# Weighted values of attention in four 32-column tiles, sums by products with ones, steps taken in twos

## The chip, the cores and the metric

One Trainium2 chip with two dies of four cores; the program runs on all 8 cores, one launch, no traffic between them. Cores 2b and 2b+1 share batch element b: each owns 2048 of its 4096 tokens. The time is in device microseconds (us) of the slowest core.

Engines: PE (TensorE: weight load, then a matmul that streams up to 512 columns past the loaded weights), ACT (ScalarE), DVE (VectorE), POOL (GpSimd), SP (SyncE, which issues transfers). They wait for each other by semaphores only. PSUM, into which PE writes, has eight banks of 128 partitions x 512 fp32.

## The reference

One transformer layer in fp32: attention of 16 heads of 64 channels without a mask, then a mixture of experts. The change is in attention.

```python
x = L0_attn_x                               # (4, 4096, 1024)
xn = _layernorm(x)
qkv = einsum('bld,ed->ble', xn, w_qkv) + b_qkv
q, k, v = split(qkv)                        # 16 heads of 64
attn = softmax(einsum('blhc,bmhc->bhlm', q, k) / 32)      # 4096 x 4096 for each head
heads = einsum('bhlm,bmhc->blhc', attn, v)
x = x + einsum('bld,ed->ble', heads, w_o) + b_o + xn
...                                         # then: layernorm, router (top 2 of 8), experts, a shared expert
```

## The kernel before

**Stages.** Projection of the first head pair (0 to 171 us); attention (171 to 1430); output projection, second norm and router (to about 1535); shared expert (to about 1885); experts (to the end).

**Attention.** A loop over 1024 steps `g`. Eight pairs of heads `p`, 128 steps ("ticks") each; four blocks `P` of a pair, one for each 512 query columns; 32 steps `j` of a block, one for each 128 keys. A step is:

- `scores(g)`: two products on PE with 64 contraction rows each, one for each head, in the upper and lower half of the array (`tile_position` row 0 and row 64), into banks 0 and 1, or 2 and 3 of PSUM. They are issued one step ahead and wait until the exponential of two steps back has read these banks.
- one exponential on ACT over 128 x 1024, from PSUM into one of three buffers `PT`, in bf16. It waits (semaphore `pv`) until the weighted product of three steps back has read its buffer.
- `weighted(g)`: two products on PE, one for each head, 128 contraction rows, 65 weight columns (64 channels of V and a column of ones, whose result is the sum of the exponentials), into partitions 0 to 64 of bank 4 and of bank 5, added up over the 32 steps of the block.

**A block's end.** DVE copies both results out (`copies`: four copies) and releases banks 4 and 5 (`cp`); then it splits the row of sums into two bf16 parts (`sums_high`, `sums_low`), PE spreads them over 128 partitions by two products with `sel` in a borrowed bank 6 or 7 (`spread`), DVE takes that out (`sums`), inverts it in halves (`inverse`) and multiplies (`scaled`), which gives `HDS`. PE does no weighted products at j = 1, and those of j = 0 and 1 together at j = 2; there they wait for `cp`.

**Filling work.** Between the steps PE does the projections of the next pair in quanta (`unit_pe`; `UNITS`, with "q", "k", "v" units of 8 quanta, "s" and "g" for the sampled scores that guard the exponential; in the last pair part of the output projection). A quantum is one product of 512 columns, or two of 256. `quota(p, tick)` spreads a pair's quanta evenly over ticks 8 to 126. Units write to banks 6 and 7 in turn; DVE takes them out (`evac`), PE waits for that in `claim`. The order on each engine is the program's order; nothing else reorders it.

**Beside that** POOL casts the weights of the experts to bf16 by transfers of 1 MB (`cast_expert`), and loads each pair's projection weights, and SP loads `SW` from the last pair on.

Of the kernel before, what the change touches and what calls it, by code (L numbers as in the profile page):

```python
# [8 lines left out]
F32 = mybir.dt.float32  # L9
# [18 lines left out]
NCONST = 12  # L28
FILL0, FILL1 = 8, 127


def pair_units(p):

    q = [("q", s, 8) for s in range(4)]
    sg = [("s", i, 3 if p < 6 else 2) for i in range(8)] + [("g", 0, 3), ("g", 1, 3)]
# [18 lines left out]

def quota(p, tick):

    if tick < FILL0:
        return 0
    return min(QEND[p][-1], -(-(tick - FILL0 + 1) * QEND[p][-1] // (FILL1 - FILL0)))


def done_tick(p, k):
    t = FILL0
    while quota(p, t) < QEND[p][k]:
        t += 1
    return t
# [3 lines left out]


def unit_no(p, kind, i):
    return UNO[p][UNITS[p].index(next(x for x in UNITS[p] if x[:2] == (kind, i)))]


def borrow(P):


    p, t = divmod(P + 1, 4)
    if p == 8:  # L80
        return 5, UTOT
    if t == 0:
        return 5, UNO[p][0]
    best = None
    for tick in range(32 * t + 5, 32 * t + 17):
        k = next((i for i in range(len(UNITS[p])) if DT[p][i] >= tick), None)
        if k is None or UNITS[p][k][0] in "sgw":
            continue
        room = min(tick - (DT[p][k - 1] if k else FILL0 - 1), DT[p][k] - tick)
        if best is None or room > best[0]:  # L90
            best = (room, tick, UNO[p][k] + 1)
    return best[1:] if best else (32 * t + 5, UTOT)


BORROW = [borrow(_P) for _P in range(32)]
LENT = {_n: _P for _P, (_k, _n) in enumerate(BORROW)}

# [5 lines left out]
def declare(nc, E):  # L103
# [8 lines left out]
    E["d_sel"] = nc.dram_tensor("sel", [128, 2, 128], BF16, kind="ExternalInput")  # L112
# [11 lines left out]
def memory(nc, E):  # L124
# [30 lines left out]
    sb("sel", [128, 2, 128], BF16, 5376)  # L155

    sb("PT", [128, 3, 1024], BF16, 5984)
# [5 lines left out]
    sb("VA0", [128, 32, 260], BF16, kf + 81920)  # L163
# [4 lines left out]
    sb("VA1", [128, 32, 260], BF16, kf + 128768)  # L168
# [3 lines left out]
    sb("RL", [128, 512], F32, kf + 159744)  # L172
    sb("LR", [128, 2, 512], BF16, kf + 161792)
# [51 lines left out]
def semaphores(nc, S):  # L225
    for s in ("const", "idb", "wv", "st", "xn", "tp", "ted", "tea", "k0", "k0e", "v0", "v0e",
# [167 lines left out]
def samples_pe(nc, E, n, i):  # L394

    TE = nc.tensor
    K = E[f"KP{n % 2}"]
    TE.matmul(E["PS"][:, 6, :], K[0:64, 512 * i:512 * i + 128], E["QSAMP"][0:64, :],
              start=True, stop=True, tile_position=(0, 0))
    return TE.matmul(E["PS"][:, 7, :], K[64:128, 512 * i:512 * i + 128], E["QSAMP"][64:128, :],  # L400
                     start=True, stop=True, tile_position=(64, 0))
# [10 lines left out]
def proj_act(nc, E, S):  # L412
# [30 lines left out]
    def values(n):  # L443
        AC.wait_ge(S["v0"], n + 1)
        AC.activation(E["VA0"][:, 2 * n:2 * n + 2, :].rearrange("p c (h e) -> p c h e", e=65)[
            :, :, :, 0:64], PS[:, 4 + n % 2, :].rearrange("p (c h e) -> p c h e", c=2, e=64),
            AF.Copy).then_inc(S["v0e"], 1)
# [20 lines left out]
def proj_dve(nc, E, S):  # L468
# [31 lines left out]
    for m in range(2):  # L500
        VE.memset(E[f"VA{m}"].rearrange("p c (h e) -> p c h e", e=65)[:, :, :, 64], 1.0)
# [66 lines left out]
def unit_pe(nc, E, S, p):  # L568
# [72 lines left out]
def project(nc, E, ps, t, j, h, done):  # L641
# [6 lines left out]
    TE.matmul(ps, E["onesb"][0:32, :], E["LR"][0:32, h, :], start=False,  # L648
# [1087 lines left out]
```

## Time and profile before

| | us |
|---|---|
| three runs of the kernel | 2833.57, 2845.95, 2992.64 (median 2845.95) |
| the profiled execution's own time | 2849.32 |
| its span, slowest core (7) | 2847.8 |
| spans of the cores 0 to 3 | 2809.2 to 2817.4 |
| spans of the cores 4 to 7 | 2824.2 to 2847.8 |

The span reaches from the first instruction of a core to its last; the time is 1.5 us more. PE's busy time counts a matmul from its start to its end, and matmuls overlap, so work on PE is read from the distance between starts.

### The profile page before, as it was taken

The numbers are of one execution on the slowest core, as the hardware profiler recorded it, in microseconds if no ns is written. First come the engines' busy times: TensorE is split into PE (matmuls) and PEld (weight loads), VectorE is DVE, ScalarE is ACT, GpSimd is POOL, SyncE is SP. The second block draws the span as 40 slices with busy tenths as digits, with TensorE's granted clock in tenths as the row PEclk, the third lists the DMA queues.
The fourth block names the chain that finished last, engine by engine and source line by source line (L and its number), as shares of the span: only waits on it lengthen the run. The fifth ranks groups of instructions, "written<-read, shape, count | busy, mean of one in ns | idle before, by whom it ended". The sixth has DMA issues, their size and how long they took to land.

```text
span 2847.8 us, 39913 instructions; the slowest of 8 cores (2809.2 to 2847.8 us)
## 1 busy us (share of the span) xinstructions
PE 2640.4 (93%) x13361; PEld 1124.9 (40%) x13361; DVE 955.7 (34%) x1604; ACT 1395.3 (49%) x1451; POOL 406.9 (14%) x446
## 2 busy tenths in 40 slices
PE   4679999999999999999989999899979979999998
PEld 2423333333333333222246444344434434444444
DVE  5423434344343434343466322122212212211221
ACT  4558888888898888999933111001111111111111
POOL 0000000000000000000000000014423323332341
PEclk9789999999999999999989999999989989988899
DMA  9856765646546366655044001982592493672226
GB/s 210 173 104 112 114 109 85 116 74 104 104 67 112 60 119 109 114 107 192 8 166 183 5 1 28 304 266 35 129 292 34 106 308 41 164 231 50 34 35 210
DMA packets 95951, 342.74 MB, mean 120 GB/s; under 512 B 50432, under 2 KB 55072, under 8 KB 83520
## 3 DMA queue, kind: packets, MB, share of 16 engines
q0 software_dynamic: 71008, 265.67, 44.6%
q1 hardware_dynamic: 18368, 65.74, 6.8%
q10 hardware_dynamic: 6384, 8.79, 1.2%
q8 instruction: 119, 1.95, 0.3%
q14 instruction: 72, 0.59, 0.1%
HBM read 803.80 MB, written 161.48 MB: 339 GB/s over the span
## 4 chain that ended last, share of the span: by engine, by line
PE 80%; DMA 9%; DVE 5%; DVEq 2%; issue 2%; ACT 1%; SPq 1%; POOL 0%; ACTq 0%; POOLq 0%
PE PS L681 19%; PE PS L666 10%; PE PS L1550 9%; PE PS L1535 9%; PE PS L1560 9%; PE PS L1030 7%; DMA XBG<-x2s,TOKW 5%; PE PS L586 5%; PE PS L600 2%; PE PS L1073 2%; DMA XT<-x_kv 2%; PE PS L645 2%; DVEq L778 1%; DMA out<-YB 1%; PE PS L1529 1%
## 5 line engine op out<-in xcount | busy, mean ns | idle before, releaser
L739 ACT ACTIVATE PT<-PS,NEGG 128x1024 bf16<-128x1024 f32 x1024 | 1109.5, 1117 | 168.0 <-PE PS L668 107.6
L681 PE MATMUL PS<-PT,VA 128*65 128x512 bf16 x2048 | 638.1, 393 | 42.5 <-DVE RL L772 42.5
L1607 ACT ACTIVATE SILH<-PS 128x512 bf16<-128x512 f32 x156 | 93.1, 597 | 876.2 <-PE PS L1550 836.0
L666 PE MATMUL PS<-QP,KP 64*128 64x512 bf16 x1024 | 395.6, 386 | 8.5 <-ACT PT L739 5.6
L668 PE MATMUL PS<-QP,KP 64*128 64x512 bf16 x1024 | 397.0, 388 | 0.0
L1550 PE MATMUL PS<-W13S,XBT 128*128 128x512 bf16 x1248 | 310.9, 394 | 0.0
L1560 PE MATMUL PS<-W13S,XBT 128*128 128x512 bf16 x1248 | 304.7, 388 | 0.0
L1535 PE MATMUL PS<-W2S,HTB 128*128 128x512 bf16 x1248 | 291.2, 388 | 0.0
L1636 DVE TENSOR_TENSOR SILH<-PS,SILH 128x512 bf16<-128x512 f32 x156 | 107.9, 692 | 468.4 <-PE PS L1560 365.1
L681 PEld LDWEIGHTS PS<-PT,VA 128*65 128x65 bf16 x2048 | 148.9, 110 | 287.3 <-issue 286.3
L666 PEld LDWEIGHTS PS<-QP,KP 64*128 64x128 bf16 x1024 | 94.7, 93 | 353.0 <-issue 351.6
L1030 PE MATMUL PS<-XL2T,SW 128*128 128x512 bf16 x1024 | 222.8, 379 | 2.6 <-DVE HT L1167 2.6
L586 PE MATMUL PS<-XH,WKQ 128*128 128x512 bf16 x672 | 219.6, 379 | 0.0
L1423 POOL DMA_INDIRECT W13S<-w13b,IDX x156 | 156.4, 1002 | 397.4 <-PE PS L1030 153.7
L1550 PEld LDWEIGHTS PS<-W13S,XBT 128*128 128x128 bf16 x1248 | 124.4, 101 | 149.2 <-issue 35.6
L1535 PEld LDWEIGHTS PS<-W2S,HTB 128*128 128x128 bf16 x1248 | 122.5, 99 | 144.5 <-issue 27.7
L1560 PEld LDWEIGHTS PS<-W13S,XBT 128*128 128x128 bf16 x1248 | 119.5, 100 | 125.7 <-issue 24.7
L1626 DVE COPY HTB<-PS 128x512 bf16<-128x512 bf16 x156 | 66.3, 425 | 267.0 <-PE PS L1529 252.8
L1030 PEld LDWEIGHTS PS<-XL2T,SW 128*128 128x128 bf16 x1024 | 99.9, 98 | 122.3 <-issue 4.0
L1107 ACT ACTIVATE TH<-PS 128x512 bf16<-128x512 f32 x64 | 38.2, 597 | 185.1 <-PE PS L1030 185.1
L1073 PE MATMUL PS<-SW,HT 128*128 128x512 bf16 x512 | 114.6, 387 | 11.7 <-DVE YB L1210 11.1
L600 PE MATMUL PS<-WVP,XH 128*128 128x256 bf16 x768 | 123.3, 273 | 0.0
(169 smaller groups left out, 2153.9 us busy)
## 6 DMA issues: line engine op xcount, KB each, us to landing
w13b<-w13f POOLq DMA_DIRECT2D x64, 1024.0 KB, 8.9
w2b<-w2f POOLq DMA_DIRECT2D x32, 1024.0 KB, 8.9
XT<-x_kv SPq DMA_DIRECT2D x32, 512.0 KB, 11.9
wsb<-wsf POOLq DMA_DIRECT2D x14, 1024.0 KB, 9.8
SW<-wsb SPq DMA_DIRECT2D x14, 1024.0 KB, 15.6
XY<-x_kv SPq DMA_DIRECT2D x16, 512.0 KB, 5.0
yscr<-XY SPq DMA_DIRECT2D x16, 512.0 KB, 4.9
x2s<-XL SPq DMA_DIRECT2D x16, 512.0 KB, 3.1
```

The source lines that it names most:

```text
L586: mm = TE.matmul(unit_bank(E, u), E["WKQ"][:, n % 2, 1 if kind == "q" else 0, dc, :], E["XH"][:, dc, 512 * i:512 * i + 512], start=(dc == ...
L600: mm = TE.matmul(unit_bank(E, u)[:, 256 * e:256 * e + 256], E["XH"][:, dc, o:o + 128], E["WVP"][:, m % 2, dc, :], start=(dc == 0), stop=(d ...
L666: TE.matmul(PS[:, b, :], K[0:64, 128 * j:128 * j + 128], Q[0:64, 512 * t:512 * t + 512], start=True, stop=True, tile_position=(0, 0))
L668: TE.matmul(PS[:, b + 1, :], K[64:128, 128 * j:128 * j + 128], Q[64:128, 512 * t:512 * t + 512], start=True, stop=True, tile_position=(64, ...
L681: mm = TE.matmul(PS[0:65, 4 + a, :], V[:, j, o:o + 65], E["PT"][:, g % 3, 512 * a:512 * a + 512], start=(j == 0), stop=(j == 31))
L739: AC.activation(E["PT"][:, g % 3, :], PS[:, 2 * (g % 2):2 * (g % 2) + 2, :].rearrange("p a q -> p (a q)"), AF.Exp, bias=E["NEGG"][:, P:P + ...
L1030: mm = TE.matmul(PS[:, (2 * i + k) % 4, :], W[:, dc, k, o:o + 128], E[f"XL2T{t}"][:, dc, :], start=(dc == 0), stop=(dc == 7))
L1073: mm = TE.matmul(PS[:, second_bank(q), :], E[f"HT{t}"][:, hc, 128 * j:128 * j + 128], SW[:, r, o:o + 512], start=(hc == 0), stop=(hc == 15))
L1423: GP.indirect_dma_start(out=E[f"W13S{s}{c}"].rearrange("p a k h -> p (a k h)"), out_offset=None, in_=w13[c], in_offset=off(ap=E["IDX"][:, ...
L1535: mm = TE.matmul(PS[:, 4 + h, :], E["HTB"][:, hc, :], E[f"W2S{n % 2}{h}"][:, hc, :], start=(hc == 0), stop=(hc == 15))
L1550: mm = TE.matmul(PS[:, g % 2, :], E["XBT"][:, dc, :], E[f"W13S{s}{c}"][:, dc, 0, :], start=(dc == 0), stop=(dc == 7))
L1560: mm = TE.matmul(PS[:, 2 + g % 2, :], E["XBT"][:, dc, :], E[f"W13S{s}{c}"][:, dc, 1, :], start=(dc == 0), stop=(dc == 7))
```

## The change

`weighted` now handles two steps `g` and `g+1` at once: four tiles of 32 columns each (two for each head, `tile_position` column 0, 32, 64, 96), all with 128 contraction rows and into bank 4, first for `g`, then for `g+1`; then four products with 32 columns of ones into bank 5, one for each head and step (heads 0, 0, 1, 1 by steps `g`, `g+1`), which give the sums on 32 partitions each. 12 products replace 4. `V` loses its columns of ones. `PT` has five buffers. At a block's end DVE does two copies of 128 partitions, four additions of 32 partitions (`sums`), and `inverse` and `scaled` as before; `spread`, `sums_high`, `sums_low`, `sel` and the borrowed bank are gone. Filling work is issued at j = 1, 2, 5, 7, ... 31 only (`share`), never in a step that issues weighted products; the last "s" unit has 6 quanta. The product with ones that adds the bias in the output projection (`project`) takes 128 rows instead of 32. The part of the last block (`sums`, `inverse`, `scaled` of block 31) stands ahead of the output projection in DVE's order instead of inside it.

On PE, in the middle of the first pair, where the filling work is L586 (before) and L569 (after): one step in a row of scores (L666, L668), weighted products (L681) and quanta, before:

```order
L586 MATMUL PS<-XH,WKQ 128x512
L666 MATMUL PS<-QP_72,KP_77 128x512
L668 MATMUL PS<-QP_72,KP_77 128x512
L681 MATMUL PS<-PT,VA_76 65x512 x2
L586 MATMUL PS<-XH,WKQ 128x512 x2
L666 MATMUL PS<-QP_72,KP_77 128x512
L668 MATMUL PS<-QP_72,KP_77 128x512
L681 MATMUL PS<-PT,VA_76 65x512 x2
L586 MATMUL PS<-XH,WKQ 128x512 x2
```

After (L388 is scores, both heads; L662 the eight products with V; L668 the four with ones):

```order
L668 MATMUL PS<-PT,onesb 32x512 x4
L388 MATMUL PS<-QP_70,KP_75 128x512 x2
L569 MATMUL PS<-XH,WKQ 128x512 x3
L388 MATMUL PS<-QP_70,KP_75 128x512 x2
L662 MATMUL PS<-PT,VA_74 32x512 x8
L668 MATMUL PS<-PT,onesb 32x512 x4
L388 MATMUL PS<-QP_70,KP_75 128x512 x2
L569 MATMUL PS<-XH,WKQ 128x512 x3
L388 MATMUL PS<-QP_70,KP_75 128x512 x2
```

What moved: the weighted products of two steps stand together, and the quanta of two steps stand together in the other step.

On PE at the start of the second block of the first pair, j = 1 and j = 2, before (L600 and L583 are quanta too, of a "v" unit, two products each; the row of four L681 is j = 2, with the weighted products of j = 0 and j = 1):

```order
L666 MATMUL PS<-QP_72,KP_77 128x512
L668 MATMUL PS<-QP_72,KP_77 128x512
L600 MATMUL PS<-WVP,XH 128x256 x4
L666 MATMUL PS<-QP_72,KP_77 128x512
L668 MATMUL PS<-QP_72,KP_77 128x512
L681 MATMUL PS<-PT,VA_76 65x512 x4
L600 MATMUL PS<-WVP,XH 128x256 x4
```

After, j = 1 to j = 4; the first L662 below is j = 3:

```order
L388 MATMUL PS<-QP_70,KP_75 128x512 x2
L569 MATMUL PS<-XH,WKQ 128x512 x3
L388 MATMUL PS<-QP_70,KP_75 128x512 x2
L569 MATMUL PS<-XH,WKQ 128x512 x3
L388 MATMUL PS<-QP_70,KP_75 128x512 x2
L662 MATMUL PS<-PT,VA_74 32x512 x8
L668 MATMUL PS<-PT,onesb 32x512 x4
L388 MATMUL PS<-QP_70,KP_75 128x512 x2
L662 MATMUL PS<-PT,VA_74 32x512 x8
L668 MATMUL PS<-PT,onesb 32x512 x4
L388 MATMUL PS<-QP_70,KP_75 128x512 x2
```

What moved: the first weighted products of a block stand one step later, behind two steps that carry six quanta instead of one that carries two.

```diff
-NCONST = 12
-FILL0, FILL1 = 8, 127
+NCONST = 11
+NPT = 5
...
+def share(p, tick):
+
+    j = tick % 32
+    if tick < (10 if p == 7 else 1) or tick > 125:
+        return 0
+    return int(j in (1, 2) or j > 4 and j % 2 == 1)
...
+    return -(-SHARE[p][tick] * QEND[p][-1] // SHARE[p][-1])
...
+def both_heads(TE, PS, b, K, k, Q, q):
+
+    for a in range(2):
+        mm = TE.matmul(PS[:, b + a, :], K[64 * a:64 * a + 64, k:k + 128],
+                       Q[64 * a:64 * a + 64, q:q + 512], start=True, stop=True,
+                       tile_position=(64 * a, 0))
+    return mm
...
-    TE.matmul(ps, E["onesb"][0:32, :], E["LR"][0:32, h, :], start=False,
+    TE.matmul(ps, E["onesb"][:], E["LR"][:, h, :], start=False,
...
     def weighted(g):
+
         P, j = divmod(g, 32)
         p = P // 4
         V = E[f"VA{p // 2 % 2}"]
-        TE.wait_ge(S["exp"], g + 1)
-        for a in range(2):
-            if j == 0 and P >= 1:
-                TE.wait_ge(S["cp"], 2 * P - 1 + a)
-            o = 65 * (2 * (p % 2) + a)
-            mm = TE.matmul(PS[0:65, 4 + a, :], V[:, j, o:o + 65],
-                           E["PT"][:, g % 3, 512 * a:512 * a + 512],
-                           start=(j == 0), stop=(j == 31))
-        mm.then_inc(S["pv"], 1)
...
+        TE.wait_ge(S["exp"], g + 2)
+        if j == 0 and P >= 1:
+            TE.wait_ge(S["cp"], P)
+        for d in range(2):
+            for c in range(4):
+                o = 128 * (p % 2) + 32 * c
+                mm = TE.matmul(PS[32 * c:32 * c + 32, 4, :], V[:, j + d, o:o + 32],
+                               E["PT"][:, (g + d) % NPT, 512 * (c // 2):512 * (c // 2) + 512],
+                               start=(j + d == 0), stop=(j + d == 31),
+                               tile_position=(0, 32 * c))
+        for c in range(4):
+            a, d = divmod(c, 2)
+            mm = TE.matmul(PS[32 * c:32 * c + 32, 5, :], E["onesb"][:, 0:32],
+                           E["PT"][:, (g + d) % NPT, 512 * a:512 * a + 512],
+                           start=(j == 0), stop=(j == 30), tile_position=(0, 32 * c))
+        mm.then_inc(S["pv"], 2)
...
-        if j == 0:
-            if g > 0:
-                weighted(g - 1)
-        elif j == 2:
+        if j == 3:
+            weighted(g - 3)
+        elif j % 2 == 0 and j != 2 and g > 0:
             weighted(g - 2)
-            weighted(g - 1)
-        elif j != 1:
-            weighted(g - 1)
-        if g >= 32 and tick == BORROW[g // 32 - 1][0]:
-            spread(g // 32 - 1)
...
-        if g >= 3:
-            AC.wait_ge(S["pv"], g - 2)
+        if g >= NPT:
+            AC.wait_ge(S["pv"], g - NPT + 1)
...
+        VE.tensor_copy(E["CP"][:], PS[:, 4, :])
+        VE.tensor_copy(E["RL"][:], PS[:, 5, :]).then_inc(S["cp"], 1)
+
+    def sums(a):
+        if a == 0:
+            VE.drain()
+        for c in range(2):
+            o = 64 * a + 32 * c
+            VE.tensor_tensor(out=E["RZ"][o:o + 32, :], in0=E["RL"][64 * a:64 * a + 32, :],
+                             in1=E["RL"][64 * a + 32:64 * a + 64, :], op=ALU.add)
...
+            if j in (2, 3):
+                sums(j - 2)
+            if j in (5, 7):
+                inverse(j // 2 - 2)
+            if j == 9:
                 scaled(P - 1)
...
     copies(31)
-    sums_high(31)
-    sums_low(31)
+    sums(0)
+    sums(1)
+    inverse(0)
+    inverse(1)
+    scaled(31)
```

## Rows read from the trace of the kernel before

**Rows 1.** the page: the span, and busy us (share) xinstructions of each engine

```profile
span 2847.8 us, 39913 instructions; the slowest of 8 cores (2809.2 to 2847.8 us)
...
PE 2640.4 (93%) x13361; PEld 1124.9 (40%) x13361; DVE 955.7 (34%) x1604; ACT 1395.3 (49%) x1451; POOL 406.9 (14%) x446
```

**Rows 2.** windows of core 7: stretch, us, busy us (xinstructions) by engine

```profile
core 7: us, PE busy (x) PEld busy (x) DVE busy (x) ACT busy (x) POOL busy (x), PEclk, DMA share, GB/s
...
171.00:331.00 160.00, 153.50 (x763) 54.25 (x759) 56.57 (x74) 139.66 (x129) 9.70 (x18) 0.98 0.64 109
...
1277.00:1430.00 153.00, 144.90 (x634) 42.52 (x634) 61.04 (x89) 139.93 (x131) 0.00 (x0) 1.00 0.28 101
1430.00:1535.00 105.00, 95.34 (x532) 56.81 (x531) 78.56 (x197) 32.58 (x43) 0.00 (x0) 0.92 0.52 181
```

**Rows 3.** lines, 171.2 to 1430.6 us: count | busy us, mean ns | idle before

```profile
L739 ACT ACTIVATE PT<-PS,NEGG 128x1024 bf16<-128x1024 f32 x1024 | 1109.5, 1117 | 168.0 <-PE PS L668 107.6 <-PE PS L681 54.0 <-issue 1.5
L681 PE MATMUL PS<-PT,VA 128*65 128x512 bf16 x2048 | 638.1, 393 | 42.5 <-DVE RL L772 42.5
...
L798 DVE RECIPROCAL RL<-RL 128x256 f32<-128x256 f32 x62 | 104.6, 1726 | 2.9
...
L536 DVE TENSOR_REDUCE CM<-PS 128x8 f32<-128x1024 f32 x56 | 68.5, 1224 | 35.7 <-PE PS L400 35.7
```

**Rows 4.** timeline of PE, a dense stretch: start us, duration us, what

```profile
684.22 0.39 PE L666 MATMUL PS<-QP,KP 64*128 64x512 bf16 x1
684.22 0.39 PE L668 MATMUL PS<-QP,KP 64*128 64x512 bf16 x1
684.53 0.62 PE L681 MATMUL PS<-PT,VA 128*65 128x512 bf16 x2
684.99 0.59 PE L586 MATMUL PS<-XH,WKQ 128*128 128x512 bf16 x2
685.52 0.39 PE L666 MATMUL PS<-QP,KP 64*128 64x512 bf16 x1
...
686.61 0.39 PE L666 MATMUL PS<-QP,KP 64*128 64x512 bf16 x1
```

**Rows 5.** timeline of ScalarE, a stretch of steps without filling work

```profile
1328.21 17.18 ACT L739 ACTIVATE PT<-PS,NEGG 128x1024 bf16<-128x1024 f32 x17 [0.61 <-PE PS L668]
```

**Rows 6.** timelines of VectorE and ScalarE at the end of a block

```profile
652.39 0.68 DVE L771 COPY CP<-PS 64x512 f32<-64x512 f32 x1 [2.57 <-PE PS L681]
...
654.51 0.69 DVE L772 COPY RL<-PS 1x512 f32<-1x512 f32 x1
...
656.04 1.11 ACT L739 ACTIVATE PT<-PS,NEGG 128x1024 bf16<-128x1024 f32 x1 [1.89 <-PE PS L681]
```

**Rows 7.** timeline of PE: four transposes ahead of products of 512 columns

```profile
2199.81 0.39 PE L1529 MATMUL PS<-identb,SILH 128*128 128x128 bf16 x4
2200.03 1.89 PE L1560 MATMUL PS<-W13S,XBT 128*128 128x512 bf16 x8
```

**Rows 8.** timeline of PE: a product with 32 weight columns, then scores

```profile
1300.02 0.39 PE L625 MATMUL PS<-SW,BVL 128*32 128x512 bf16 x1
1300.34 0.39 PE L666 MATMUL PS<-QP,KP 64*128 64x512 bf16 x1
```

**Rows 9.** timeline of PE behind the last step of attention

```profile
1430.16 1.89 PE L645 MATMUL PS<-SW,HDS 128*128 128x512 bf16 x8
1431.98 0.39 PE L648 MATMUL PS<-LR,onesb 32*128 32x512 bf16 x1
1432.30 1.90 PE L645 MATMUL PS<-SW,HDS 128*128 128x512 bf16 x8
...
1437.64 1.94 PE L1006 MATMUL PS<-identf,XL 128*128 128x128 f32 x8 [3.12 <-DVE RL L772]
1439.37 3.62 PE L645 MATMUL PS<-SW,HDS 128*128 128x512 bf16 x8
```

**Rows 10.** source L300, POOL's last casting transfers: durations ns, first to last us

```profile
L300 POOL DMA_DIRECT2D w2b<-w2f x32: 491/491/613, 931.7 to 1260.6; - x32
```

More of the change, by code:

```diff
@@ L27 @@
 CF_REV, CF_IOTA, CF_PID, CF_RB = 0, 8, 48, 49
-NCONST = 12
-FILL0, FILL1 = 8, 127
+NCONST = 11
+NPT = 5
 def pair_units(p):
     q = [("q", s, 8) for s in range(4)]
-    sg = [("s", i, 3 if p < 6 else 2) for i in range(8)] + [("g", 0, 3), ("g", 1, 3)]
+    sg = [("s", i, 3 if i < 7 else 6) for i in range(8)] + [("g", 0, 3), ("g", 1, 3)]
     if p < 6:
@@ L52 @@
         for _p in range(8)]
+def share(p, tick):
[3 more added lines that the diff above has]
+    return int(j in (1, 2) or j > 4 and j % 2 == 1)
+SHARE = [[sum(share(_p, _t) for _t in range(_tick + 1)) for _tick in range(128)]
+         for _p in range(8)]
 def quota(p, tick):
-    if tick < FILL0:
+    if tick < 0:
         return 0
-    return min(QEND[p][-1], -(-(tick - FILL0 + 1) * QEND[p][-1] // (FILL1 - FILL0)))
+    return -(-SHARE[p][tick] * QEND[p][-1] // SHARE[p][-1])
 def done_tick(p, k):
-    t = FILL0
+    t = 0
     while quota(p, t) < QEND[p][k]:
@@ L69 @@
 DT = [[done_tick(_p, _k) for _k in range(len(UNITS[_p]))] for _p in range(8)]
[L72 to L96, printed above, removed]
 def blk(n):
@@ L172, in memory @@
     sb("RL", [128, 512], F32, kf + 159744)
+    sb("RZ", [128, 512], F32, kf + 124928)
     sb("LR", [128, 2, 512], BF16, kf + 161792)
@@ L723, in attn_pe @@
                 pass
-    weighted(1023)
-    post_pe(nc, E, S, spread)
+    weighted(1022)
+    post_pe(nc, E, S)
 def attn_act(nc, E, S):
@@ L797, in inverse @@
             VE.drain()
-        VE.reciprocal(E["RL"][:, 256 * half:256 * half + 256],
-                      E["RL"][:, 256 * half:256 * half + 256])
+        VE.reciprocal(E["RZ"][:, 256 * half:256 * half + 256],
+                      E["RZ"][:, 256 * half:256 * half + 256])
     def scaled(P):
@@ L902, in attn_dve @@
                 evac(p, kind, i, u)
-    post_dve(nc, E, S, copies, sums_high, sums_low, sums, inverse, scaled)
+    post_dve(nc, E, S, copies, sums, inverse, scaled)
 def evac_o(nc, E, S, t, j, h, ps, done):
@@ L1133, in post_act, with post_dve @@
                      in_=y3[k][:, 512 * h:512 * h + 512]).then_inc(S["yb"][q % 4], 16)
-def post_dve(nc, E, S, copies, sums_high, sums_low, sums, inverse, scaled):
+def post_dve(nc, E, S, copies, sums, inverse, scaled):
     VE = nc.vector
@@ L1177, in post_dve @@
             out_unit(t + 1, j, 1)
-            if k == 1:
-                sums(31)
-                inverse(0)
-                inverse(1)
-                scaled(31)
             columns(k)
@@ L1693 @@
     cf[:, CF_RB:CF_RB + 8] = np.asarray(L0_ffn_rb, dtype=np.float32)
-    sel = np.zeros((128, 2, 128), dtype=ml_dtypes.bfloat16)
-    for a in range(2):
-        sel[64, a, 64 * a:64 * a + 64] = 1
-        sel[96, a, 64 * a:64 * a + 64] = 1
     wT = np.ascontiguousarray(w_qkv.T)
```

97 lines of the change are left out of this document (17 added, 80 removed), and 4 rows, old and new, of the table at.

## The prediction

> **What bounds the kernel now.** I read the page first: the span is 2847.8 us and PE is busy for 93% of it [rows 1]. Then the windows, for the stage that the change touches: attention is 171 to 1430 us, its first pair takes 160 us with PE busy 153.5 and ACT 139.7, its last 153 us with 144.9 and 139.9 [rows 2]. Busy shares that near each other don't say who sets the pace, so I went on to single steps. The lines show the exponential 1024 times at 1117 ns, with ACT idle 168 us in all, most of it until the scores (L668, 107.6) or a weighted product (54.0) [rows 3]: ACT waits for PE. The timeline of a dense stretch gives PE's step in starts [rows 4]:
> - Both score products start together (684.22). The weighted products follow 0.31 us later, although a full product lasts only 0.216 (eight products in 1.89 us with the last one 0.38 long: (1.89 - 0.38) / 7 [rows 9]). So scores to weighted costs 0.216 plus a change of 0.10 between array layouts.
> - The two weighted products merge to 0.62, so the second starts 0.24 after the first, and the quanta 0.22 after that (684.99). Two quanta reach the next scores at 685.52: 0.216 + 0.31, again a change of 0.10.
> - A step is then 0.32 + 0.24 + 0.216n + 0.31, n the quanta: 1.30 with two (684.22 to 685.52) and 1.09 with one (to 686.61). Exactly: 0.873 + 0.216n.
>
> ACT's own floor shows where steps carry no quanta: 17 exponentials in 17.18 us, (17.18 - 1.11) / 16 = 1.00 us each [rows 5]. Dense steps carry 1.6 quanta on average, 1.23 us: PE is the bound there, by 0.2 us a step. At a block's end PE and ACT stand still: DVE's first copy starts at 652.39, the fourth (starting at 654.51, 0.69 long) ends at 655.2, and ACT gets its next exponential at 656.04 after 1.89 us idle [rows 6].
>
> As a check on this reading, a middle pair before: 94 dense steps with 160 quanta, 94 x 0.873 + 160 x 0.216 = 116.6; 34 steps at ACT's floor, 34; four block ends at the 1.9 of ACT's idle time, 7.6; three spreads of two products, 1.3. Sum 159.5 us, beside 160 read [rows 2].
>
> **Weighted products.** Two steps now take three groups of four 32-column tiles. If the four tiles of a group stream at once, a group costs one product, 0.216. The trace has no product in column tiles. Its nearest row is the score pair: two tiles in different rows of the array, same start [rows 4]; a product of 32 columns in the full array costs 0.32 up to the next scores like any other [rows 8], so narrowness alone gains nothing. If they overlap, a step with weighted products costs 0.32 + 0.216 + 0.216 + 0.31 = 1.063 + x, and a step with n quanta 0.415 + 0.216n, 1.063 for three. There are still four changes of layout in two steps. For x: with 65 columns the second product came 0.026 late (0.242 instead of 0.216), which I read as the load of these 65 columns behind a change of layout; four loads of 32 are 128 columns, 0.05, and the offsets between tiles, which the score pair shows to be under 0.01, add 0.01. I take x = 0.06. The lowest x is -0.10 (a change of layout that costs nothing here), the highest with overlap 0.06 + 2 x 0.05 = 0.16 (each group shows its loads); without overlap it is 9 x 0.216 = 1.94.
>
> Can the sequencer feed this? Two steps are 12 products and 12 loads in 0.65 us, 27 ns each. Four transposes with their loads went in 2200.03 - 2199.81 = 0.22 us, 27 ns each [rows 7]. It just fits, and the steps around are sparser.
>
> "TensorE: Matmul & The Clock Gate" of the Trainium skill (Part 3, Packing small matmuls) gives for three column tiles of 512 columns a measured gain of 2.38 times and a span of one product plus 4 ns a tile. By that, no run shown, the group costs 0.228 and x is about 0.04: the sum would be 7 us lower.
>
> **Pairs 0 to 5.** The 160 quanta of q, k, v lie in ticks 1 to 103: 52 steps with weighted products, 52 x 1.123 = 58.4; 52 slots, 52 x 0.415 + 160 x 0.216 = 56.1. Two neighbours average 1.10, above ACT's 1.00, so PE still sets the pace: 114.5 us. The 24 ticks left hold samples and guards, at the floor: 24. Sum 138.5, six pairs 831.
> **Pairs 6 and 7.** In pair 6, 96 quanta in 94 ticks: 47 x 1.123 + 47 x 0.415 + 20.7 = 93.0, below ACT's 94: the floor decides, 129 with a little for pieces of three quanta. Pair 7 has 124 quanta of which 20 are empty: 128.5.
> **Block ends.** DVE now makes two copies, 2 x 0.69, and the first weighted products of a block come two steps and a scores later: 2 x 1.06 + 0.32 = 2.4 us after the last ones, of which 0.2 pass until these end, against 1.4 of copies and 0.1 of waits. That hides it by 0.8 us; without the cover it would be at most 1.9 again at 32 ends, 61 us. The five buffers let ACT run on meanwhile. The new additions (4 x 0.69, as a copy of 512 columns), two inversions (1.73 each) and the scaling make DVE's part of a block 8.3 us of some 34, beside takings-out of 0.7 to 1.2 [rows 3]; `evac` queued behind an inversion waits at most 1.7 us, and PE needs that bank only a unit (8 quanta, 5 us) later. I add 1 us a pair for what I don't see.
> Attention: 831 + 129 + 128.5 + 8 = 1096.5 instead of 1257: -160.5.
>
> **Behind attention.** Each bias product (L648) costs a change of layout before and after it (1431.98 to 1432.30 is 0.32 [rows 9]); with 128 rows it costs none: 24 x 0.19 = 4.6 less. PE stands 3.12 us for the copies and then runs eight products in 3.62 us, the low clock: (3.62 - 0.38) / 8 = 0.4 each [rows 9], 3.1 + 8 x 0.19 = 4.6 us in all. Against that DVE does 8.3 us ahead of its first output unit, where before it did four copies (2.8) and the split of the sums, and this stretch is nearly as full on DVE, 78.6 of 105 [rows 2]. I take -6, with -10 and +4 as ends.
> **Casts.** POOL's last cast starts at 1260.6, attention ends at 1430, and the router's stage behind it at 1535 [rows 2, 10]; shorter by 160 us, it ends at 1375, with the casts still done. Were they not, each (32 from 931.7 to 1260.6, 10.6 us) left over would cost its own time.
> The start of the kernel, the shared expert and the experts keep their work: 0.
>
> **Sum.** 2849.3 - 160.5 - 6 = 2683. The median of the runs stands 3.4 us under the profiled execution, so I predict 2680 us, 5.8% less.
>
> **Rivals.**
> A. *Loads are not hidden.* Every group waits for its four loads after the products ahead of it, as if behind a change of layout: a group costs 0.32 and x is 3 x 0.10, say 0.32. Dense pairs then take 52 x 1.383 + 56.1 + 24 = 152, pair 6 about 140, pair 7 135: 1187 + 8, so -62, and 2780 us. For it: the load of 65 columns already shows 0.026. Against it: loads of full products are hidden now. The same page of the Trainium skill (What overlaps and what doesn't) has it that loads overlap running products only when their rows differ, which column tiles never do; by that rule this is what happens, 2780 us. The trace speaks half against it: in full products, all of the same 128 rows, the loads do hide [rows 9].
> B. *Tiles do not overlap.* All four use all 128 rows, and if the array streams only one set of columns through its rows at a time, x is 1.94: 1024 / 2 x (2.126 + 1.94) = 2080 us of attention, +820, about 3670 us. It decides from a group of 0.36 us on (x of 0.43 brings attention back to 1257). Tiles that overlap two by two give x = 0.65, 1360 us and 2945 us, slower too. For it: the only overlap that the trace shows is between different rows. Against it: the array's results leave by columns, and the tiles write different partitions.
> C. *ACT's floor.* If layout changes beside column tiles cost little, attention nears 1024 x 1.00 plus ends, 1035 us: 2620.
> D. *It comes out even.* If x lies near 0.43 by a change of layout that costs 0.3 beside column tiles instead of 0.1 (twice in two steps), the result is within 2%, near 2846.
>
> **How the numbers follow.** My case (x from 0 to 0.16, 2655 to 2725 us) 0.70; A 0.10; B 0.10; C 0.06; D 0.04. Two per cent, 57 us, is about what a measurement of this kernel can tell from no change. Faster by more: my case, A (2780 is 2.3% less) and C, 0.86; within: 0.04; slower: B, 0.10. The range takes my case with the ends of the costs behind attention, part of C and most of the way to A: 2635 to 2765, which leaves out about 0.2.
>
> **What the new profile would show.** Four tiles of a group starting within some 15 ns, three groups 0.216 apart; steps of about 1.12 and 1.06 in turn in dense stretches, 1.00 in the last 24 ticks of a pair; no idle PE at j = 3 until DVE's copy; attention ending near 1268 us, at a clock as before. Behind it the bias product 0.216 from its neighbours. What would make it wrong: tiles one behind another; a start of the second group later than 0.24; a PE whose instructions come slower than 27 ns; a wait for `cp` at j = 3; a clock that falls under four busy tiles, which at 1.2 instead of 2.4 GHz would double each of PE's terms.

## The result, and the profile after it

The changed kernel takes 2658.9 us, the median of ten runs; the kernel before takes 2866.5 beside it on the same chip. The ratio is 0.935, with a 95% interval of 0.929 to 0.941. In some runs the cores of one die have a lower granted clock and take longer (up to 3013.6 us here); the ratio leaves them out and the medians don't, so the ratio is not that of the two medians. Forecast were 2680 us and, against the 2845.95 us of before, a ratio of 0.942.

The page of the changed kernel, span and engines, answers to [rows 1]:

```profile
span 2649.6 us, 47112 instructions; the slowest of 8 cores (2618.8 to 2649.6 us)
...
PE 2454.6 (93%) x17393; PEld 1053.9 (40%) x17393; DVE 901.0 (34%) x1506; ACT 1363.0 (51%) x1451; POOL 406.6 (15%) x446
```

PE is busy for the same share, 93%, with 4032 instructions more and 186 us less: the page alone doesn't say whether the kernel is faster. The windows do (core 1: stretch, us, busy by engine, clock, DMA share, GB/s); they are attention with the 1.1 us up to ScalarE's next instruction, the router's stage behind it, and the experts:

```profile
164.60:1254.80 1090.20, 1047.78 (x9868) 346.77 (x9867) 451.04 (x578) 1077.28 (x1024) 62.51 (x115) 1.00 0.66 117
1254.80:1345.00 90.20, 82.73 (x489) 53.16 (x488) 70.17 (x171) 28.61 (x38) 0.00 (x0) 0.92 0.58 199
1721.50:2649.60 928.10, 874.96 (x4673) 423.04 (x4670) 197.46 (x351) 138.55 (x234) 322.96 (x301) 0.97 0.53 136
```

ACT is now busy 1077 of attention's 1090 us and PE 1048. These shares don't say who sets the pace; the starts of single steps below do. Lines of attention in the changed kernel (count | busy us, mean ns | idle before), beside [rows 3]:

```profile
L707 ACT ACTIVATE PT<-PS,NEGG 128x1024 bf16<-128x1024 f32 x1024 | 1077.3, 1135 | 31.0 <-PE PS L388 28.5 <-issue 2.0
...
L662 PE MATMUL PS<-PT,VA 128*32 128x512 bf16 x4096 | 316.0, 385 | 0.9 <-ACT PT L707 0.9
L668 PE MATMUL PS<-PT,onesb 128*32 128x512 bf16 x2048 | 199.8, 380 | 0.0
```

The exponential's idle time fell from 168.0 to 31.0 us. The wait of the weighted product for a copy (42.5 on DVE's RL before) is gone: L662 idles 0.9 us in all. PE's timeline in a dense stretch (start us, duration us), beside [rows 4]:

```profile
684.60 0.39 PE L388 MATMUL PS<-QP,KP 64*128 64x512 bf16 x2
684.92 0.82 PE L569 MATMUL PS<-XH,WKQ 128*128 128x512 bf16 x3
685.67 0.39 PE L388 MATMUL PS<-QP,KP 64*128 64x512 bf16 x2
...
687.84 0.39 PE L388 MATMUL PS<-QP,KP 64*128 64x512 bf16 x2
688.16 0.61 PE L662 MATMUL PS<-PT,VA 128*32 128x512 bf16 x8
688.60 0.39 PE L668 MATMUL PS<-PT,onesb 128*32 128x512 bf16 x4
688.92 0.39 PE L388 MATMUL PS<-QP,KP 64*128 64x512 bf16 x2
```

One product is 0.38 to 0.39 us long here, and the four of L668 together last 0.39: they start within 0.01 of one another. The eight of L662 last 0.61, one product and 0.22 to 0.23 more: two groups. From scores to scores a weighted step takes 688.92 - 687.84 = 1.08 us, a step with three quanta 1.07, and ACT could do a step in 1.00 [rows 5]: PE still sets the pace here.

The end of a block, PE and then DVE (in brackets idle us and what ended it), beside [rows 6]:

```profile
614.62 0.39 PE L668 MATMUL PS<-PT,onesb 128*32 128x512 bf16 x4
...
617.42 0.61 PE L662 MATMUL PS<-PT,VA 128*32 128x512 bf16 x8
```

```profile
615.18 0.69 DVE L738 COPY CP<-PS 128x512 f32<-128x512 f32 x1 [0.82 <-PE PS L668]
615.79 0.68 DVE L739 COPY RL<-PS 128x512 f32<-128x512 f32 x1
616.56 2.78 DVE L746 TENSOR_TENSOR RZ<-RL 32x512 f32<-32x512 f32 x4
```

The second copy ends at 616.47, 0.95 us ahead of the first weighted product of the next block at 617.42. Forecast was a cover of 0.8.

The stages (attention from the first exponential's start to the last one's end, the others by their first products; min, median, max over the 8 cores, us):

| stage | before | after | median |
|---|---|---|---|
| attention | 1258.3, 1261.0, 1269.4 | 1089.0, 1089.7, 1090.5 | -171.3 |
| router's stage | 98.3, 98.4, 98.4 | 89.2, 91.2, 91.4 | -7.2 |
| shared expert | 370.7, 371.9, 375.5 | 370.2, 374.7, 376.6 | +2.8 |
| experts | 912.5, 925.7, 948.1 | 893.8, 922.8, 928.0 | -2.9 |

The slowest cores differ by 2847.8 - 2649.6 = 198 us, of which attention is 169. Most of the rest is in stages that the change leaves alone. 20 us are the experts of the slowest core, which before were these:

```profile
1899.50:2847.80 948.30, 898.78 (x4673) 429.34 (x4671) 197.61 (x351) 138.39 (x234) 322.98 (x301) 0.94 0.50 133
```

The same 4673 products at a granted clock of 0.94, against 0.97 after. Another 7 us lie ahead of attention, which begins at 164.6 instead of 171.3; other cores begin between 158.7 and 171.3 in both kernels.

### The profile page after: what moved, and what is told of

It is laid out like the page before. It is cut to its first block, busy times and chain, and to the rows that moved or that the text cites. A ratio compares the mean times of both kernels' runs of the same rounds, so it can differ in the third digit from the quotient of the medians.

```text
span 2649.6 us, 47112 instructions; the slowest of 8 cores (2618.8 to 2649.6 us)
## 1 busy us (share of the span) xinstructions
PE 2454.6 (93%) x17393; PEld 1053.9 (40%) x17393; DVE 901.0 (34%) x1506; ACT 1363.0 (51%) x1451; POOL 406.6 (15%) x446
## 4 chain that ended last, share of the span: by engine, by line
PE 71%; DMA 12%; ACT 10%; issue 3%; DVE 3%; DVEq 1%; ACTq 0%; POOL 0%; SPq 0%; POOLq 0%
PE PS L388 10%; ACT PT L707 9%; PE PS L1479 9%; PE PS L1494 9%; PE PS L1504 8%; PE PS L978 8%; PE PS L662 8%; PE PS L569 6%; DMA XBG<-x2s,TOKW 6%; PE PS L583 3%; DMA out<-YB 3%; PE PS L668 3%; DMA YB<-yscr 2%; PE PS L628 2%; DMA XT<-x_kv 1%
## 5 line engine op out<-in xcount | busy, mean ns | idle before, releaser
L707 ACT ACTIVATE PT<-PS,NEGG 128x1024 bf16<-128x1024 f32 x1024 | 1077.3, 1135 | 31.0 <-PE PS L388 28.5
L388 PE MATMUL PS<-QP,KP 64*128 64x512 bf16 x2048 | 400.4, 386 | 33.6 <-ACT PT L707 32.1
L662 PE MATMUL PS<-PT,VA 128*32 128x512 bf16 x4096 | 316.0, 385 | 0.9 <-ACT PT L707 0.9
L1494 PE MATMUL PS<-W13S,XBT 128*128 128x512 bf16 x1248 | 303.4, 387 | 0.0
L1504 PE MATMUL PS<-W13S,XBT 128*128 128x512 bf16 x1248 | 297.6, 382 | 0.0
L1479 PE MATMUL PS<-W2S,HTB 128*128 128x512 bf16 x1248 | 282.1, 379 | 0.0
L388 PEld LDWEIGHTS PS<-QP,KP 64*128 64x128 bf16 x2048 | 103.0, 92 | 424.8 <-issue 424.1
L668 PE MATMUL PS<-PT,onesb 128*32 128x512 bf16 x2048 | 199.8, 380 | 0.0
L569 PE MATMUL PS<-XH,WKQ 128*128 128x512 bf16 x672 | 191.7, 385 | 0.0
L284 POOL DMA_DIRECT2D w13b<-w13f x64 | 31.8, 497 | 587.7 <-DMA w13b<-w13f 587.7
L1374 POOL DMA_INDIRECT W2S<-w2b,IDX x78 | 77.1, 988 | 292.0 <-PE PS L1479 220.9
```

The lines of the kernel that those rows point to most:

```text
L388: mm = TE.matmul(PS[:, b + a, :], K[64 * a:64 * a + 64, k:k + 128], Q[64 * a:64 * a + 64, q:q + 512], start=True, stop=True, tile_position ...
L569: mm = TE.matmul(unit_bank(E, u), E["WKQ"][:, n % 2, 1 if kind == "q" else 0, dc, :], E["XH"][:, dc, 512 * i:512 * i + 512], start=(dc == ...
L662: mm = TE.matmul(PS[32 * c:32 * c + 32, 4, :], V[:, j + d, o:o + 32], E["PT"][:, (g + d) % NPT, 512 * (c // 2):512 * (c // 2) + 512], star ...
L668: mm = TE.matmul(PS[32 * c:32 * c + 32, 5, :], E["onesb"][:, 0:32], E["PT"][:, (g + d) % NPT, 512 * a:512 * a + 512], start=(j == 0), stop ...
L707: AC.activation(E["PT"][:, g % NPT, :], PS[:, 2 * (g % 2):2 * (g % 2) + 2, :].rearrange("p a q -> p (a q)"), AF.Exp, bias=E["NEGG"][:, P:P ...
L1479: mm = TE.matmul(PS[:, 4 + h, :], E["HTB"][:, hc, :], E[f"W2S{n % 2}{h}"][:, hc, :], start=(hc == 0), stop=(hc == 15))
```

## The experiments

The theory: attention falls because the four tiles of a group run at once, so two steps take three groups of 0.22 us instead of four products, and because block ends are covered and every second step is free for quanta. The rivals: it is only the order of steps and the buffers; tiles overlap partly; loads or layout changes pay part of it back.

**1. One step at a time.** Column tiles stay; each step has its own weighted products, four tiles of V and two of ones.

```diff
-        TE.wait_ge(S["exp"], g + 2)
+        TE.wait_ge(S["exp"], g + 1)
...
-            a, d = divmod(c, 2)
+        for a in range(2):
+            c = 2 * a + g % 2
...
-        elif j % 2 == 0 and j != 2 and g > 0:
             weighted(g - 2)
+            weighted(g - 1)
+        elif j not in (1, 2) and g > 0:
+            weighted(g - 1)
```

> The changed kernel with one step at a time: behind each step's scores one group of four V tiles and one group of two tiles of ones (one for each head), fills still at odd j only, five buffers and the block end as changed. My account of PE (a group 0.216, a change of layout 0.10 more) gives a step without quanta 0.86 us and a step with three quanta 1.60 (0.32 + 0.22 + 0.32 + 0.43 + 0.31, one layout change more), 2.46 for two steps against 2.17 in the changed kernel: dense stretches lose 52 x 0.29 = 15 us a pair, in the last two pairs 12 each, so attention about 1090 + 113 = 1200 us and the time about 2770. Rival: the tiles alone bring the gain, and taking steps in twos brings nothing: attention within 20 us of 1090, time about 2665.

Measured: attention 1204.6 us (median of the cores), 2765.9 in all, the ratio 0.975 (0.968 to 0.982), which is near the two per cent that can be told from no change. Two steps of PE:

```profile
700.50 0.39 PE L388 MATMUL PS<-QP,KP 64*128 64x512 bf16 x2
...
701.37 0.39 PE L388 MATMUL PS<-QP,KP 64*128 64x512 bf16 x2
701.69 0.40 PE L661 MATMUL PS<-PT,VA 128*32 128x512 bf16 x4
701.92 0.39 PE L666 MATMUL PS<-PT,onesb 128*32 128x512 bf16 x2
702.24 0.83 PE L583 MATMUL PS<-WVP,XH 128*128 128x256 bf16 x6
703.00 0.39 PE L388 MATMUL PS<-QP,KP 64*128 64x512 bf16 x2
```

A step without quanta takes 0.87 (700.50 to 701.37), the one shown 1.63, together 2.50 instead of 2.16: one group of ones more (0.22) and one layout change more, between L666 and L583 (702.24 - 701.92 = 0.32). So with tiles, taking the steps in twos is worth 115 of the 171 us.

**2. Whole-array products in the new order.** Twos, five buffers and the new block ends stay; per step two products of 65 columns. The ones products are left out and the sums are a constant, so the output is not the reference's. The two copies at a block's end take 64 partitions each.

```diff
-            for c in range(4):
+            for a in range(2):
+                o = min(128 * (p % 2) + 64 * a, 191)
+                mm = TE.matmul(PS[0:65, 4 + a, :], V[:, j + d, o:o + 65],
+                               E["PT"][:, (g + d) % NPT, 512 * a:512 * a + 512],
+                               start=(j + d == 0), stop=(j + d == 31))
```

> The changed kernel with the weighted products of before (65 columns over the whole array, one for each head and step, banks 4 and 5), four of them for two steps; schedule, five buffers and two copies at a block's end stay. The sums are left out (RL holds a constant) and the last head's columns are shifted, so the output is not the reference's. Four products instead of three groups: a step with weighted products costs 0.32 + 0.24 + 3 x 0.216 + 0.10 = 1.31 instead of 1.087, two steps 2.39 instead of 2.17. My account: 52 x 0.22 = 11.5 us a pair, about 9 each in the last two, attention about 1090 + 87 = 1177, time about 2745. So the tiles would be worth some 87 us and the schedule the other 85 of the 170. Rival: the gain comes from the block ends and buffers alone, attention stays under 1110. Other rival: it comes from the tiles alone, attention about 1255.

Measured: 1181.2 us of attention, 2731.0 in all (profiled execution).

```profile
699.93 0.39 PE L388 MATMUL PS<-QP,KP 64*128 64x512 bf16 x2
700.25 1.05 PE L662 MATMUL PS<-PT,VA 128*65 128x512 bf16 x4
701.23 0.39 PE L388 MATMUL PS<-QP,KP 64*128 64x512 bf16 x2
701.55 0.83 PE L583 MATMUL PS<-WVP,XH 128*128 128x256 bf16 x6
702.32 0.39 PE L388 MATMUL PS<-QP,KP 64*128 64x512 bf16 x2
```

Two steps take 2.39, 0.23 more than 2.16: a fourth group of 0.22. 52 such pairs of steps are 12.0 us, and a middle pair does take 149.5 instead of 137.5. So order, buffers and block ends are worth 80 us by themselves, most of it at the block ends (between the starts of a block's third and fourth exponential lie 2.83 us before and 1.10 here, means over 31 block ends and all cores: 31 x 1.73 = 54), and tiles add 91. The 115 us of experiment 1 overlap with these 91 and are not to be added to them. Both experiments together: tiles pay only in twos. One step at a time (1204.6) they need as many groups in two steps as whole-array products in twos (1181.2), namely four, and a layout change more. Whole-array products one step at a time with the new block ends were not run.

**3. The same twelve products, all in one tile.** The first and last step of a block keep their tiles; in between all channels and sums go to the first tile, the ones products too, so the output is not the reference's.

```diff
-                mm = TE.matmul(PS[32 * c:32 * c + 32, 4, :], V[:, j + d, o:o + 32],
+                e = c if j + d in (0, 31) else 0
+                mm = TE.matmul(PS[32 * e:32 * e + 32, 4, :], V[:, j + d, o:o + 32],
```

> The changed kernel with all products of steps 2 to 29 of a block in the first column tile instead of four (same count, same operands, results piled up in the first 32 partitions, so the output is not the reference's). This is the price of no overlap. If products in one tile stand one behind another at 0.216: 12 x 0.216 + 0.2 + 1.08 for two steps = 4.1 us, 28 of 32 steps, attention about 512 x (0.875 x 4.1 + 0.125 x 2.15) = 1970 us, time about 3550. Rival: the gain does not rest on the tile's place, attention within 50 us of 1090.

Measured: 1936.4 us of attention, 3501.9 in all.

```profile
701.37 0.39 PE L388 MATMUL PS<-QP,KP 64*128 64x512 bf16 x2
701.68 1.90 PE L663 MATMUL PS<-PT,VA 128*32 128x512 bf16 x8
703.42 1.03 PE L670 MATMUL PS<-PT,onesb 128*32 128x512 bf16 x4
704.38 0.39 PE L388 MATMUL PS<-QP,KP 64*128 64x512 bf16 x2
```

Eight products take 703.42 - 701.68 = 1.74 us, 0.217 each; in four tiles they take 0.44. It is the tiles' places in the array that bring the overlap, not the 32 columns. Rival B would have cost this in all 32 steps of a block instead of 28.

**4. Fewer buffers for the exponentials.** `NPT = 5` becomes 3, and 4.

> The changed kernel with three exponential buffers instead of five. The exponential of step g+1 then waits for the weighted products that stand behind the scores of g+1, so scores, weighted products and exponential form one chain every two steps: 0.39 + 0.32 + 0.67 + 0.17 and 0.1 of waits is about 1.6 us from these scores to that exponential, where the exponential before it allowed 1.1 to 1.2. Worked through for all steps: about 2.65 us for two steps instead of 2.1, attention about 1360 us, time about 2920, slower than before. Rival: buffers matter only at block ends, attention about 1090 + 32 x 1 = 1120.

> The changed kernel with four exponential buffers. With four, the exponential of step g+1 waits for weighted products that stand one step earlier than with three, which in the middle of a block are done in time; what stays are the block ends, where the first weighted products come only at j = 3. By the chain there 0.4 to 0.5 us an end, 15 us in all: attention 1105, time about 2675. Rival: each missing buffer costs about half of what two cost (266 us), attention about 1220.

Measured: attention 1356.0 us with three, 1103.2 with four; in all 2916.9 and 2664.5. With three, ScalarE and PE take turns:

```profile
600.51 0.39 PE L668 MATMUL PS<-PT,onesb 128*32 128x512 bf16 x4
601.02 2.12 ACT L707 ACTIVATE PT<-PS,NEGG 128x1024 bf16<-128x1024 f32 x2 [0.41 <-PE PS L668]
602.28 0.39 PE L388 MATMUL PS<-QP,KP 64*128 64x512 bf16 x2 [0.29 <-ACT PT L707]
```

The exponentials start only when the ones products have freed their two buffers, and two steps take 1.01 + 1.51 = 2.52 us (601.02 to 603.54, the next exponential). The mean over the whole of attention is 2.65, as expected, since at a block's end the fourth exponential starts 2.75 us behind the third. The twos without the buffers would have been slower than before; the fourth brings 253 us of attention and the fifth 14. In the whole time, with one run each, the fifth buffer's gain can't be told from none.

**5. The bias product with 32 rows again.**

```diff
-    TE.matmul(ps, E["onesb"][:], E["LR"][:, h, :], start=False,
+    TE.matmul(ps, E["onesb"][0:32, :], E["LR"][0:32, h, :], start=False,
```

> The changed kernel with the bias product of the output projection over 32 rows again, as before. If each of the 24 bias products behind attention costs a change of array layout before and after it, 24 x 0.19 = 4.6 us, the stretch from the last exponential to the shared expert goes from 91.2 to about 95.8 us on every core. The eight of the last pair are covered by ScalarE's floor: attention stays at 1090. Rival: the stretch is set by VectorE (it idles only some 20 of 91 us there), so it stays within 1 us of 91.2 and what was saved behind attention came from somewhere else.

Measured: the router's stage 92.0 us instead of 91.2, medians of the cores; 2663.4 us in all. Of the 4.6 us that the prediction gave to this edit, 0.8 show in the medians. But these medians stand at different granted clocks, 0.94 here and 0.93 in the changed kernel. Cores at 0.94 in both (the row of core 7 of the changed kernel, then of core 0 of this experiment) differ by 3.0 us:

```profile
1252.10:1341.30 89.20, 81.55 (x501) 52.93 (x502) 70.97 (x176) 28.54 (x38) 0.00 (x0) 0.94 0.59 201
```

```profile
1253.60:1345.80 92.20, 85.73 (x492) 51.12 (x501) 71.13 (x176) 28.49 (x39) 0.00 (x0) 0.94 0.58 195
```

Core 1 of the changed kernel runs the same program as its core 7, has a second stretch at the lower clock (1309.7 to 1313.1, granted 0.51) and takes 91.2 us, 2.0 more. Over all cores at 0.94, of this experiment and of the changed kernel's two executions, the difference is 2.3 to 3.9. So the bias products are worth about 3 us, and most cores of the changed kernel lose 2 again at the lower clock; whether the edit causes that isn't shown. The rival (within 1 us) fits the medians, but its reason doesn't: at equal clock PE's work does count, so VectorE alone doesn't set the stage.

**6. Quanta in every step,** beside weighted products too.

```diff
-    return int(j in (1, 2) or j > 4 and j % 2 == 1)
+    return int(j in (1, 2) or j > 4)
```

> The changed kernel with the quanta in every step from j = 5 on instead of in odd steps only, so that steps with weighted products carry quanta too. Five changes of layout in two steps instead of four, and quanta of two steps in pieces: 0.10 more in two steps, 52 times in each of six pairs, 31 us, up to 54 where single steps with two quanta and weighted products (1.6 us) keep ScalarE waiting. Attention 1120 to 1145 us. Rival: only the number of products counts, attention within 5 us of 1090.

Measured: attention 1139.9 us, 50 more, and 2700.0 in all. In each weighted step quanta add a change of layout (702.29 to 702.62 and 702.62 to 702.94: 0.33 and 0.32 for two halves of a quantum, 0.22 long together):

```profile
702.29 0.39 PE L668 MATMUL PS<-PT,onesb 128*32 128x512 bf16 x4
702.62 0.39 PE L583 MATMUL PS<-WVP,XH 128*128 128x256 bf16 x2
702.94 0.39 PE L388 MATMUL PS<-QP,KP 64*128 64x512 bf16 x2
```

**7. The changed kernel again, and two stalls taken out.** The trace of the changed kernel shows one long stall of PE in attention, in pair 6, where the sampled scores meet a block's end (DVE, then PE):

```profile
1092.67 1.22 DVE L522 TENSOR_REDUCE CM<-PS 128x8 f32<-128x1024 f32 x1
1093.93 1.39 DVE L746 TENSOR_TENSOR RZ<-RL 32x512 f32<-32x512 f32 x2
```

```profile
1094.04 0.39 PE L388 MATMUL PS<-QSAMP,KP 64*128 64x512 bf16 x2 [2.98 <-DVE CM L522]
```

PE's next sample needs the bank that DVE's maximum reads, and the maximum stands behind the copies and sums of the block. The experiment moves pair 6's samples from tick 93 to tick 107 (the last "s" unit of this pair goes back to three quanta), and the last block's sums and inversions behind the fourth output unit.

```diff
+    if p == 6:
+        n, early = SHARE[6][tick], SHARE[6][106]
+        return -(-n * 96 // early) if n <= early else min(QEND[6][-1], 96 + 3 * (n - early))
...
-    sums(0)
-    sums(1)
-    inverse(0)
-    inverse(1)
-    scaled(31)
...
+            if k == 1:
+                sums(0)
+                sums(1)
+                inverse(0)
+                inverse(1)
+                scaled(31)
```

> The changed kernel with its two remaining stalls moved. First, in pair 6 the sampled scores start at tick 107 instead of 93, so that none falls on the block end at ticks 97 to 105, where the trace shows PE 3 us idle behind VectorE's maximum and the low clock after it: pair 6 goes from 133.7 to about 129 us. Second, sums, inversions and scaling of the last block stand behind the fourth output unit again in VectorE's order: PE's 5.7 us wait in the output projection shrinks; the stretch behind attention goes from 91.2 to about 88. Together 8 us, 0.3%, so ratio to the kernel before about 0.932 to the 0.935 of the changed kernel, within the noise of the whole time. Rival for the first: the maximum of the samples is slow wherever it stands, pair 6 stays at 133. Rival for the second: VectorE's work is the sum anyway, the stretch stays at 91.

> The changed kernel as it is, once more, on the chip of the three others, to compare them with: about 2655 us, attention 1090, the stretch behind it 91.2, pair 6 133.7 (if that stall is of the program and not of that execution).

Measured, as ratios to the kernel before on the same chip: the changed kernel 0.941 (0.933 to 0.949), without the stalls 0.939 (0.932 to 0.946), no difference that can be told. Inside, in medians of the cores: pair 6 falls from 133.8 to 128.7 us, pair 7 stays (129.2 and 129.4; the 131.5 of core 3, the slowest in that execution, is its own), and attention takes 1087.4 instead of 1090.4. The missing 2 us are in the middle pairs: on four of the eight cores one of them is some 4 us longer, where PE stands 2.2 us (up to 747.20 on core 1) with no releaser in the profile and then runs at the lower clock. Core 6 of the changed kernel's repeat has one such pair too. Where this comes from is open. Behind attention, DVE and PE of the changed kernel:

```profile
1256.92 0.69 DVE L738 COPY CP<-PS 128x512 f32<-128x512 f32 x1 [0.24 <-issue]
...
1265.19 0.74 DVE L860 SCALAR_TENSOR_TENSOR XY<-XY,R,PS 128x512 f32<-128x512 f32 x1
```

```profile
1270.01 3.55 PE L962 MATMUL PS<-wr,X32T 128*128 128x8 f32 x16 [5.72 <-DVE XL2T L1098]
```

PE waits 5.72 us while DVE works through copies, sums, inversions and the first output units. PE of the experiment, whose attention ends 5.2 us earlier (last exponential's end 1248.5 instead of 1253.7; it also began 3.2 us earlier on that core):

```profile
1258.90 1.85 PE L965 MATMUL PS<-wr,X32T 128*128 128x8 f32 x16
...
1272.57 1.94 PE L957 MATMUL PS<-identf,XL 128*128 128x128 f32 x8 [7.92 <-DVE LG L1106]
```

The first wait is gone, and the sixteen small products behind it take 1.85 us instead of 3.55; but a later wait of 7.92 us has come, where DVE does the same work behind the fourth output unit. The stage takes 91.9 us, 91.2 without the edit: moving DVE's work about gains nothing.

**8. The sums left out.** Ones products only at a block's first step, so the output is not the reference's: what is the next bound?

```diff
-        for c in range(4):
+        for c in range(4 * (j == 0)):
```

> The changed kernel without the products with ones, save at j = 0 of each block (the sums are then those of two steps, so the output is not the reference's). It takes 0.216 from PE in two steps: 2.17 becomes 1.95, below the 2.00 of two exponentials. If ScalarE's floor of 1.00 us is the next bound, attention ends at 1024 x 1.00 plus ends, 1030 to 1045 us, not at 1090 - 512 x 0.2 = 985, and dense steps take 1.00. Time about 2605. Rival: the products with ones lie in PE's idle time already, attention stays at 1090.

Measured: attention 1045.0 us, 2594.6 in all; ScalarE's timeline:

```profile
639.68 25.60 ACT L707 ACTIVATE PT<-PS,NEGG 128x1024 bf16<-128x1024 f32 x25
```

(25.60 - 1.11) / 24 = 1.02 us a step here, and 0.996 to 0.997 in the median of each core's steps. Without the ones products (200 us busy) only 45 us are won: ScalarE's floor stands there.

## Why the prediction was right, and where it wasn't

**What bounds, and the step's formula: right.** PE set the pace by starts, not by its busy share, and the additive model (0.32 to the next layout, 0.22 a group, 0.31 back) gave 1200 and 1177 us for experiments 1 and 2, which took 1204.6 and 1181.2.

**Tiles overlap, loads are hidden: right, and x is smaller.** A group costs 0.22 as taken. x was put at 0.06, and is 1.084 - 1.063 = 0.021, with 1.084 the mean of the 300 weighted steps at ticks 1 to 103 of pairs 0 to 5 (core 1): the loads show some 0.01 us and not 0.05, so the 65-column row was the wrong one to scale by columns. On the other side a step with three quanta takes 1.081 instead of 1.063, since the second quantum starts 0.226 after the first behind a change of layout. 52 x (-0.039) + 52 x 0.018 = -1.1; 138.5 - 1.1 = 137.4, and middle pairs take 137.2 to 137.8. By the rule on packing that the prediction took from "TensorE: Matmul & The Clock Gate" of the Trainium skill (one product and 4 ns a tile) x would be about 0.04; 0.021 is nearer to that than to my 0.06, and the tiles of a group do start 4 ns apart in the median. Its rule that loads overlap only when rows differ (same page, What overlaps and what doesn't) gave rival A, 2780 us. The trace speaks against it: second groups on the same 128 rows start 0.22 to 0.23 after the first, with four loads between, and even in one and the same tile products with new weights follow each other by 0.217 (experiment 3). "TensorEngine Tiling (Array Packing)" of the Trainium skill (Key Properties) has it that different tiles load weights and multiply in parallel; with that the trace agrees.

**Rivals B, C and D: refuted by the timeline.** The four tiles of a group start together, which rules out B, and the layout changes beside them cost 0.10, which rules out D. B's price was real: all in one tile costs 0.217 a product and makes the kernel 3502 us (experiment 3). C's floor exists, but PE's 1.08 a step lies above it; only without the ones products does ScalarE bound the dense steps (experiment 8, 1045 us).

**Block ends: right with one exception.** From a block's third exponential to its fourth it is 1.09 us where it was 2.83 (means over 31 block ends and all cores). But pair 6 took 133.7 and not 129: the prediction counted its quanta and didn't lay its samples (from tick 93) beside the block end at tick 96. Experiment 7 takes 5.1 us off this pair by moving them. The stall shows in each of the eight cores.

**The allowance: not needed.** From exponential to exponential pairs 0 to 7 take 138.8, 137.8, 137.4, 137.2, 137.5, 137.5, 133.7 and 128.1 us, in sum 1088.0, where before it was 1257.2. 831 became 826.2 (-4.8), 129 became 133.7 (+4.7), 128.5 became 128.1 (-0.4), and the 8 us for what isn't seen were not used: 1096.5 - 8.5 = 1088.0. That they weren't is in part luck: the stall in pair 6 is just what they stood for, and the cheaper steps of pairs 0 to 5 happen to pay for it.

**Behind attention: the size is near, its split failed.** Forecast -6, measured -7.2. The step that failed is "24 x 0.19 = 4.6 less" for the bias products. On PE a bias product now stands 0.21 to 0.22 from its neighbours, as said, where it was 0.31 and 0.32. But the stage gains 0.8 us by that in the medians and 3.0 at equal granted clock (experiment 5): PE alone doesn't pace it. The remaining 4 us are DVE's side and the clock (granted 0.91 before, 0.93 after, over the stage), and were not taken apart. The waits of the changed kernel and of the one before in that stage (for what by whom: total us, count, longest):

```profile
DVE XY L860 <- PE PS L631: 7.7, 11, 2.1
PE PS L962 <- DVE XL2T L1098: 5.7, 1, 5.7
```

```profile
DVE XY L912 <- PE PS L648: 11.2, 12, 3.8
PE PS L1006 <- DVE RL L793: 5.5, 1, 5.5
PE PS L1006 <- DVE RL L772: 3.1, 1, 3.1
```

Before, PE stood 3.1 us for DVE's copies and 5.5 for the taking-out of the spread sums; now it stands 5.7 once. DVE's waits for output units fell from 11.2 to 7.7 us, and its busy time in the stage from 74.2 to 70.9: its 8.3 us of work at the head replace some 10 us in two places (1434.57 to 1439.82 and 1450.70 to 1455.53 on core 7 before). The prediction also took the low clock behind PE's first wait to go; it is still there, behind the 5.7 us (3.55 us for sixteen products that take 1.85 in experiment 7). From the last exponential's end to the fourth set of eight transposes it is now 32.8 us instead of 40.1, and to the fifth 39.7 instead of 47.2: the gain is made ahead of the fourth set and kept.

**Casts: hidden, as forecast.** POOL's last one begins 75 us ahead of attention's end (source L284; durations, first to last):

```profile
L284 POOL DMA_DIRECT2D w2b<-w2f x32: 491/491/524, 855.9 to 1178.4; - x32
```

**The rest isn't zero in the slowest core, but it isn't the change.** 2683 was worked out for the profiled execution, which took 2651.3. Of the 32 us attention explains 8.5 and the router's stage 1.2; the experts of the slowest core are 20.1 shorter (granted clock 0.97 instead of 0.94), attention begins 6.7 earlier, and the shared expert is 4.9 longer. In the medians of the cores experts and shared expert change by no more than 3 us, in opposite directions. So of the 32 us some 10 are the change's own steps, and 20 go with the clock in the experts of the execution that the sum began from. The median of the runs, 2658.9, lies 21 us under the forecast.

## What to carry to other kernels

Products with few output columns can go four at a time in column tiles, but it pays only where enough of them stand in one piece: count groups and layout changes over the steps that share them (experiment 1 against the change: 115 us). Holding work back for a second step needs buffers; find how many before judging the idea (three made it 3% slower, four and five 6% faster). Where two engines pace a stage together, an edit on one of them is worth less than what it saves there (4.6 us on PE became 3), and stages are to be compared at equal granted clock. And lay each side stream of work, such as the samples in pair 6, beside the block ends: where both fall on one moment of one engine, a stall appears that no count of work shows.

## What was not expected of the hardware

- Four products on the same 128 rows, with two different moving streams in a group of V and four in the ones, run fully at once: 0.22 us a group against 4 x 0.217 in one tile. No cost of the differing sources is to be seen.
- A change of layout costs 0.10 us in every direction seen here: 64-row scores to 32-column tiles 0.316 - 0.216, back 0.312 - 0.216, tiles to full products 0.32 - 0.22. It is the change and not the narrowness that costs. "TensorEngine Tiling (Array Packing)" of the Trainium skill (Key Properties) has it that changing the tiling mode drains the engine; the trace agrees in that every such change costs time, here 0.10 us.
- The exponential's recorded duration rose from 1117 to 1135 ns, and to 1187 in experiment 8, while its starts came closer, down to 1.00 apart: the duration is no measure of its pace.
- ScalarE's exponentials of 128x1024 start no closer than 0.995 us on any core of experiment 8, where PE needs an estimated 1.95 us for two steps (2.16 less one group of 0.22): that is ScalarE's own pace.
